# Attention restructured: projections two batches ahead, row maxima one, 64-row halves of the matmul array, the bf16 split on GpSimd, maxima placed by DMA, one ring of PSUM banks

## The chip, the cores and the metric

One core of one Trainium2 chip runs the whole program: TensorE (PE in the rows; PEld is its weight load), VectorE (DVE), ScalarE (ACT), GpSimd (POOL), SyncE (SP, which issues DMAs) and the DMA queues. The metric is device microseconds of one execution. Half a per cent, some 3 us, is about what a measurement of this kernel can tell from no change.

## The reference

One hybrid layer over 4 batches of 256 tokens, 256 wide: a state-space block, a mixture of experts, attention, the experts again. The change is in attention alone:

```python
q = (x @ wq.T)...            # 32 heads of width 8
k, v = ...                   # 8 heads of width 8, each used by 4 query heads
q, k = _apply_rope(q), _apply_rope(k)
scores = einsum('bhtd,bhsd->bhts', q, k) / sqrt(8) + causal mask
y = einsum('bhts,bhsd->bhtd', softmax(scores), v)
x = x + y.reshape(B, T, D) @ wo.T
```

## The kernel before

The stages run one behind the other: `ssd_stage`, `ffn_stage` (ffn1), `attention_stage`, `ffn_stage` (ffn2). In each, every engine runs its own list of instructions in order, and semaphores tie them; nothing is reordered at run time.

Attention takes a batch as two tiles t of 128 tokens. A tile goes through a *front* and then through *scores*. The front: transposes of the normalised x (`xnT`), the projection (`qkv`), rotation, and a split of q and k into three bf16 parts each so that bf16 matmuls keep the precision (rows `qs`, `ks`: 64 wide per head, six products of parts, and three columns for the row maximum). Transposed, they are `kT`/`kz` and `qTa`. `max0` (t = 0) and `max1` (t = 1) compute scores with queries on partitions, add the mask `hide`, and VectorE reduces each PSUM bank to row maxima `top`; the negated maximum, again split in three, is written into `qs`, and all query rows are transposed once more (`qTb`). In the score pass keys lie on partitions, and the maximum's columns subtract it inside the matmul, so that ScalarE's `Exp` reads PSUM directly (`att_probs`, L867). A batch has 24 such blocks, in *slots* g: a matmul over 128 rows against `kz`, in which the other head of the pair is zero (L939), a mask matmul in 16 of them (L943), the exponential, and for every four slots the weighting with V (L958). Behind that come the division (`o`), `yT` and the output projection `wo` in bank `ot`.

The table `FRONT` says at which slot each piece of the front of a batch stands; `SEQ` sorts them, and `GO[g]` is what each engine does in slot g. Pieces go through four PSUM banks `pf`; a piece waits for the taker (ACT or DVE) of the piece four before it. Slots of batch b are counted from batch b-1's first score, so the front of batch 1 runs within the scores of batch 0, and so on. All of rotation and split is on VectorE (L748 to L776). GpSimd makes `rstd` alone, and clears tables at the start.

Of the kernel before, what the change touches and what calls it, by code (L numbers as in the profile page):

```python
# [8 lines left out]
BF16 = mybir.dt.bfloat16  # L9
# [563 lines left out]
def attention_stage(nc, x, W, tag):  # L573


    with ExitStack() as ctx:
# [10 lines left out]
        SB, FB, LAG, QUAD = 2, 4, 1, 4  # L587
        PB = 2 * QUAD - 1
        meanvar = W["meanvar"]
        rstd = sb("rstd", [P, TS])  # L590
        vareps = sb("vareps", [P, TS])
# [5 lines left out]
        qs = sb("qs", [P, TS, H, ROWS], BF16)  # L597
        ks = sb("ks", [P, TS, HKV, ROWS], BF16)
        qTa = sb("qTa", [P, G * REP, L], BF16)
        qTb = [sb(f"qTb{i}", [P, G, REP, L], BF16) for i in range(2)]  # L600
        kz = [sb(f"kz{i}", [P, G, HALF, L], BF16) for i in range(2)]
        V = [sb(f"V{i}", [P, TS, HKV, 32]) for i in range(3)]
# [7 lines left out]
        identb = sb("identb", [P, P], BF16)  # L610
        hide = sb("hide", [P, HALF, P], BF16)
# [38 lines left out]
        SLOTS = range(-1, B * NU + LAG + 4)  # L650
# [4 lines left out]
        def two_to_a_slot(first, count):  # L655
            return [first + m // 2 for m in range(count)]


# [3 lines left out]
            ("xnT", 0, "act", [-1], [5], [-2], [-3]),  # L662
            ("xnT", 1, "act", [-1], [5], [0], [-2]),
            ("qkv", 0, "dve", [-1], [6], [-1], [-1]),
            ("qkv", 1, "dve", [-1], [8], [4], [1]),
            ("kT", 0, "act", [-1], [8], [1], [1]),
# [1202 lines left out]
```

## Time and profile before

| what | us |
|---|---|
| median of 3 runs (lowest, highest) | 621.68 (619.49, 622.69) |
| the profiled execution: time | 623.39 |
| the profiled execution: span of the instructions | 621.6 |
| attention, from its first instruction (293.8) to ffn2's first (491.7) | 197.9 |
| of it ahead of the first exponential | 33.8 |

The span is 1.8 us shorter than the time of the same execution; the rest lies outside the instructions. Times in rows count from the span's start. Matmul durations hold the passage through the array; for how long one holds the next up, compare starts.

### The profile page before, as it was taken

What the parts mean: (1) busy time and instruction counts of PE and PEld (TensorE: products, weight loads), DVE (VectorE), ACT (ScalarE), POOL (GpSimd) and SP (SyncE); (2) the same over time, 40 slices, a digit from 0 to 9 for tenths busy, and PEclk for the clock granted to TensorE, in tenths of its full rate; (3) what the DMA queues carried; (4) which work ended last, traced back from release to release, by engine and by line L of the source; (5) the groups of instructions that cost most, each with busy time, mean ns of one, the idle gap of its engine ahead of it and who ended that gap; (6) DMA issues with size and microseconds to landing.
All of it is one profiled execution on the core that took longest, in us unless ns stands there. A gap on an engine that the chain in (4) does not pass through costs nothing. (4 is left out here: it accounts for less than half of the span.)

```text
span 621.6 us, 10785 instructions
## 1 busy us (share of the span) xinstructions
PE 517.1 (83%) x4132; PEld 294.9 (47%) x4132; DVE 311.6 (50%) x793; ACT 273.6 (44%) x470; POOL 155.1 (25%) x152
## 2 busy tenths in 40 slices
PE   4988998886599999991568898997987599999991
PEld 3754565533455656540244545545432255656551
DVE  4556778865352222215759686866823343222222
ACT  1756464631231751220156856666666232752110
POOL 6662558574105320005200000000000105320005
PEclk9989999998599999996679998998999899999997
DMA  6005232320492221002000000000000002231004
GB/s 228 1 23 158 85 128 72 131 93 13 181 410 107 86 78 51 18 26 69 0 2 1 1 1 1 2 0 1 1 1 1 1 1 78 89 98 43 25 27 135
DMA packets 24566, 38.32 MB, mean 62 GB/s; under 512 B 4544, under 2 KB 20672, under 8 KB 23488
## 3 DMA queue, kind: packets, MB, share of 16 engines
q1 hardware_dynamic: 22976, 33.38, 15.6%
q0 software_dynamic: 1536, 4.20, 2.1%
q8 instruction: 36, 0.59, 0.4%
q14 instruction: 18, 0.15, 0.1%
HBM read 25.63 MB, written 9.83 MB: 57 GB/s over the span
## 5 line engine op out<-in xcount | busy, mean ns | idle before, releaser
L867 ACT ACTIVATE att_probs<-att_sT 128x512 f32<-128x512 f32 x96 | 56.2, 598 | 34.9 <-PE att_sT L943 28.3
L457 PE MATMUL ffn_pd<-down_sb,ffn_hT 128*128 128x256 f32 x256 | 61.3, 382 | 2.8 <-ACT ffn_hT L401 2.7
L442 PE MATMUL ffn_gu<-gate_up_sb,ffn_xgT 128*128 128x512 f32 x128 | 58.3, 598 | 0.0
L442 PE MATMUL ffn_gu<-gate_up_sb,ffn_xnT 128*128 128x512 f32 x128 | 57.8, 594 | 0.0
L396 ACT ACTIVATE ffn_sg<-ffn_gu 128x512 f32<-128x512 f32 x36 | 21.7, 602 | 73.1 <-PE ffn_gu L442 61.1
L457 PEld LDWEIGHTS ffn_pd<-down_sb,ffn_hT 128*128 128x128 f32 x256 | 46.4, 190 | 13.9 <-issue 5.3
L252 DVE COPY ffn_xgT<-ffn_px 128x256 f32<-128x256 f32 x20 | 8.5, 425 | 77.5 <-PE ffn_px L531 77.5
L401 ACT ACTIVATE ffn_hT<-ffn_pt 128x512 f32<-128x512 f32 x36 | 21.5, 598 | 57.7 <-PE ffn_pt L554 57.7
L258 DVE TENSOR_TENSOR ffn_h<-ffn_sg,ffn_gu 128x512 f32<-128x512 f32 x36 | 24.7, 685 | 43.9 <-ACT ffn_sg L396 43.9
L780 DVE TENSOR_REDUCE att_top<-att_pf 128x2 f32<-128x512 f32 x64 | 40.5, 683 | 7.3 <-PE att_pf L928 6.9
L225 POOL DMA_INDIRECT ffn_yback<-slots_y,ffn_slot x16 | 15.5, 971 | 111.1 <-DMA slots_y<-ffn_yout 106.8
L939 PE MATMUL att_sT<-att_qTb,att_kz 128*128 128x512 bf16 x96 | 36.6, 386 | 5.5 <-ACT att_probs L867 3.0
L442 PEld LDWEIGHTS ffn_gu<-gate_up_sb,ffn_xnT 128*128 128x128 f32 x128 | 23.1, 190 | 23.8 <-issue 23.8
L442 PEld LDWEIGHTS ffn_gu<-gate_up_sb,ffn_xgT 128*128 128x128 f32 x128 | 23.0, 190 | 23.3 <-issue 23.0
L1230 POOL TENSOR_TENSOR ssd_spread<-ssd_dAq,for_ssd_sb 128x512 f32<-128x512 f32 x32 | 33.5, 1050 | 1.7 <-PE ssd_pseg L1614 0.9
L703 POOL TENSOR_TENSOR att_rstd<-att_vareps,common_sb 128x2 f32<-128x2 f32 x4 | 2.8, 702 | 115.6 <-DVE att_vareps L715 115.6
L1310 DVE SCALAR_TENSOR_TENSOR ssd_conv<-ssd_pf,for_ssd_sb,ssd_conv 128x255 f32<-128x255 f32 (+2 forms) x60 | 26.1, 476 | 10.2 <-ACT ssd_conv L1452 9.5
L213 POOL DMA_INDIRECT slots_x<-ffn_xscaled,ffn_slot x16 | 18.6, 1162 | 45.2 <-DVE ffn_xscaled L335 40.9
L1493 ACT ACTIVATE ssd_pseg<-ssd_pseg 128x512 f32<-128x512 f32 x32 | 17.1, 580 | 24.8 <-PE ssd_pseg L1614 24.6
L778 DVE TENSOR_REDUCE att_top<-att_pf 128x4 f32<-128x512 f32 x32 | 20.9, 686 | 13.7 <-PE att_pf L923 13.3
L220 POOL TENSOR_TENSOR ffn_rest_h<-ffn_rest_sg,ffn_rest_up 128x512 f32<-128x512 f32 x14 | 17.8, 1269 | 38.7 <-ACT ffn_rest_up L381 38.7
L958 PE MATMUL att_po<-att_probs,att_V 128*32 128x512 f32 x192 | 25.6, 605 | 1.2 <-ACT att_probs L867 1.1
(292 smaller groups left out, 1035.3 us busy)
## 6 DMA issues: line engine op xcount, KB each, us to landing
gate_up_sb<-gate_up SPq DMA_DIRECT2D x6, 1024.0 KB, 4.9
down_sb<-down SPq DMA_DIRECT2D x1, 4096.0 KB, 20.9
gate_up_sb<-gate_up SPq DMA_DIRECT2D x1, 3072.0 KB, 11.0
ffn_xg<-slots_x SPq DMA_DIRECT2D x20, 128.0 KB, 2.0
slots_y<-ffn_yout SPq DMA_DIRECT2D x20, 128.0 KB, 1.7
slots_x<-zeros SPq DMA_DIRECT2D x1, 2176.0 KB, 8.8
gate_up_sb<-ssd_xdt SPq DMA_DIRECT2D x128, 16.0 KB, 1.8
ffn_rest_x<-slots_x SPq DMA_DIRECT2D x14, 128.0 KB, 2.2
```

Source lines behind the costliest of these rows:

```text
L258: dve.tensor_tensor(h[u][:, :], sg[u][:, :], gu[u][:, FI:], ALU.mult).then_inc(h_ready, 1)
L396: act.activation(sg[u][:, :], gu[u][:, 0:FI], ACT.Silu).then_inc(silu_ready, 1)
L401: act.activation(hT[(u + 1) % 2][:, :, :], pt[:, :].rearrange("p (k n) -> p k n", k=KF), ACT.Copy).then_inc(hT_ready, 1)
L442: mm = pe.matmul(gu[u][:, cols], lhsT(k), W["gate_up"][:, e, k, cols], start=(k == 0), stop=(k == KD - 1))
L457: mm = pe.matmul(pd[:, 0:D], hT[u][:, k, :], W["down"][:, e, k, :], start=(k == 0), stop=(k == KF - 1))
L778: dve.tensor_reduce(top[:, 0, 4 * m:4 * m + 4], src[:, :].rearrange("p (h s) -> p h s", h=4), AX.X, ALU.max).then_inc(tk, 1)
L780: dve.tensor_reduce(top[:, 1, 2 * m:2 * m + 2], src[:, :].rearrange("p (h s) -> p h s", h=2), AX.X, ALU.max).then_inc(tk, 1)
L867: act.activation(probs[g % PB][:, :], sT[g % SB][:, :], ACT.Exp).then_inc(probs_ready, 1)
L939: mm = pe.matmul(sT[g % SB][:, :], kz[b % 2][:, kv // 2, kv % 2, sbk * P:(sbk + 1) * P], qTb[b % 2][:, kv // 2, :, tt * P:(tt + 1) * P], s ...
L958: pe.matmul(po[32 * (kv % 4):32 * (kv % 4) + 32, :], V[b % 3][:, sbk, kv, :], probs[u % PB][:, :], start=(sbk == 0), stop=(sbk == tt)).the ...
L1230: pool.tensor_tensor(spread[c % 4][:, :, :], dAq[:, c % CPT, c // CPT, :].unsqueeze(2).broadcast_to([P, HG, Q]), C["tri"].unsqueeze(1).bro ...
L1310: ins = dve.scalar_tensor_tensor(conv[:, m, k:], src[:, i * L:(i + 1) * L - k], C["conv_w"][:, m * TAPS + PAD - k:m * TAPS + PAD - k + 1], ...
```

## The change

Attention alone, with four small loads of tables (`swapped_sb`) behind those in ffn1.

- The query rows are transposed once (`qT`). The three parts of the maximum are transposed by themselves (`rows`, 96 x 128), copied by ScalarE, and six DMAs put them into rows 48 to 50 and 112 to 114 of `qT`.
- `kz` with its zeros becomes `kT`. A pair of heads is two matmuls over 64 rows each, into two banks: in the maxima (L992) and in the scores (L1015). The masks are matmuls over 64 rows as well (L998 with 64 output partitions, L1024).
- Rotation and split run on GpSimd, but for the first tile of batch 0. ScalarE copies the projection from PSUM into `raw` for it.
- Scores go by pairs of slots over three banks `sT`; weighting is three slots behind its score (LAG 3).
- `o`, `yT` and `wo` are pieces in the ring of four banks, 3, 4 and 6 slots behind the end of their group. `ot` is gone.
- For batches 2 and 3 `xnT` and `qkv` stand about 10 to 14 slots before the first score of the batch ahead of theirs, the maxima in that batch's scores. `rstd` is computed once for all tiles.

```diff
-        SB, FB, LAG, QUAD = 2, 4, 1, 4
-        PB = 2 * QUAD - 1
+        SB, FB, LAG, QUAD = 3, 4, 3, 4
+        PB = 8
...
-            ("xnT", 0, "act", [-1], [5], [-2], [-3]),
-            ("qkv", 0, "dve", [-1], [6], [-1], [-1]),
+            ("xnT", 0, "act", [-5], [-5], [-14]),
+            ("qkv", 0, "act", [-5], [-4], [-11]),
...
+        def split(eng, own, done, b, t):
+
+            q, k = qs[b % 2][:, t], ks[b % 2][:, t]
+            if TS * b + t >= 1:
+
+                eng.wait_ge(q1_copied, min(TS * b + t, TS))
+            eng.tensor_copy(parts[:, 0, :], ropeA[:, :]).then_inc(done, own.step())
...
+                    pool.wait_ge(*take_no(place("qkv", b, t, 0)))
+                    pool.wait_ge(parts_ready, TS * b + t)
+                    if b >= 3:
+
+                        pool.wait_ge(pv_done, (b - 2) * NU)
+                    pool.tensor_copy(V[b % 3][:, t, :, 0:HD], raw[:, QK:QKV].rearrange("p (h d) -> p h d", d=HD)).then_inc(split_step, own.step())
+                    rotate(pool, own, split_step, raw, t)
+                    pool.wait_ge(split_step, own.n)
+                    pool.tensor_tensor(ropeA[:, :], ropeA[:, :], ropeB[:, :], ALU.add).then_inc(raw_used, 1)
+                    pool.wait_ge(raw_used, TS * b + t)
+                    split(pool, own, split_step, b, t)
...
+                if kind == "qkv":
+                    if TS * b + t >= 2:
+                        act.wait_ge(raw_used, TS * b + t - 1)
+                    act.activation(raw[:, :], src[:, 0:QKV], ACT.Copy).then_inc(tk, 1)
...
+                    sp.wait_ge(*take_no(place("rows", b, t, 0)))
+                    for r in range(3 * HALF):
+                        row = ROWS * (r % HALF) + TYPES * HD + r // HALF
+                        sp.dma_start(qT[b % 2][row:row + 1, :, t * P:(t + 1) * P],
+                                     max_rows[G * REP * r:G * REP * (r + 1), t, :]).then_inc(max_rows_placed[t], 16)
...
+                    for w in range(per):
+                        pair = m // 2 * per + w
+                        for half in range(HALF):
+                            rows = slice(ROWS * half, ROWS * half + ROWS)
+                            pe.matmul(banks[half][:, w * width:(w + 1) * width], qT[b % 2][rows, pair, t * P:(t + 1) * P],
+                                      kT[b % 2][rows, pair // REP, 0:width], start=(w == 0), stop=False)
+                    for c in range(2):
+                        for half in range(HALF):
+                            rows, part = slice(ROWS * half, ROWS * half + ROWS), slice(ROWS * c, ROWS * c + ROWS)
+                            out = banks[half][part, :].rearrange("p (w s) -> p w s", w=per)[:, :, t * P:(t + 1) * P]
+                            mm = pe.matmul(out, identb[c != half][rows, part], hide[c != half][rows, :].unsqueeze(1).broadcast_to([ROWS, per, P]), start=False, stop=True)
...
+            def score_pair(g):
+                if g + HALF > SB:
+                    pe.wait_ge(probs_ready, g + HALF - SB)
+                banks = [sT[(g + half) % SB] for half in range(HALF)]
+                for half in range(HALF):
+                    rows = slice(ROWS * half, ROWS * half + ROWS)
+                    mm = pe.matmul(banks[half][:, :], kT[b % 2][rows, kv // 2, sbk * P:(sbk + 1) * P],
+                                   qT[b % 2][rows, REP * (kv // 2):REP * (kv // 2) + REP, tt * P:(tt + 1) * P], start=True, stop=(sbk < tt))
```

On TensorE, in the midst of a batch, before (L927 and L928 are `max1` and its mask, L939 and L943 a score and its mask, L958 the weighting of four blocks):

```order
L939 MATMUL att_sT<-att_qTb,att_kz 128x512
L943 MATMUL att_sT<-att_identb,att_hide 128x512
L927 MATMUL att_pf<-att_kz,att_qTa 128x512
L928 MATMUL att_pf<-att_hide,att_identb 128x2x128
L958 MATMUL att_po<-att_probs,att_V 32x512 x4
```

The same stretch of work now (L992 and L998 are `max1` and its masks, L1015 and L1024 a pair of scores and their masks, L1040 the weighting):

```order
L1015 MATMUL att_sT<-att_qT,att_kT 128x512 x2
L1024 MATMUL att_sT<-att_identb,att_hide 128x4x64 x4
L992 MATMUL att_pf<-att_kT,att_qT 128x256 x4
L998 MATMUL att_pf<-att_hide,att_identb 64x2x128 x4
L1040 MATMUL att_po<-att_probs,att_V 9x512 x4
```

Four matmuls of 64 rows and four masks of 64 rows now stand where two matmuls of 128 rows with their masks stood, and between instructions the shape of the array's block changes: 64 rows by 128 columns, 64 by 64, 128 by 32, whole. Counted over the whole list, the shape changes 58, 48, 43 and 27 times from the first score of batches 0 to 3 on; before it was 12 times a batch, in and out of L958.

GpSimd, from the stage's start; before, these were all its rows in attention:

```order
L703 TENSOR_TENSOR att_rstd<-att_vareps,common_sb 128x2 [waits att_var_ready]
L707 MEMSET att_kz 128x2048
L708 MEMSET att_V 128x16x23
L707 MEMSET att_kz 128x2048
L708 MEMSET att_V 128x16x23 x2
L703 TENSOR_TENSOR att_rstd<-att_vareps,common_sb 128x2 [waits att_var_ready] x3
```

Now one tile, of batch 0, t = 1, of seven alike (the other six have one row more, a copy of 128 x 32 x 24 ahead of L747):

```order
L770 COPY att_V<-att_raw 128x8x8 [waits att_parts_ready,att_taken_by_act]
L722 TENSOR_TENSOR att_ropeA<-att_raw,for_att_sb 128x320
L723 TENSOR_TENSOR att_ropeB<-att_raw,for_att_sb 128x160
L724 TENSOR_TENSOR att_ropeB<-att_raw,for_att_sb 128x160
L773 TENSOR_TENSOR att_ropeA<-att_ropeA,att_ropeB 128x320 [waits att_split_step]
L732 CAST att_parts<-att_ropeA 128x320 [waits att_q1_copied,att_raw_used]
L734 TENSOR_TENSOR att_ropeB<-att_ropeA,att_parts 128x320 [waits att_split_step]
L736 CAST att_parts<-att_ropeB 128x320 [waits att_split_step]
L738 TENSOR_TENSOR att_parts<-att_ropeB,att_parts 128x320 [waits att_split_step]
L747 COPY att_qs<-att_parts 128x32x16 [waits att_parts_ready]
L748 COPY att_qs<-att_parts 128x32x8
L750 COPY att_ks<-att_parts 128x8x24
L751 COPY att_ks<-att_parts 128x8x16
L753 COPY att_ks<-att_parts 128x8x8 [waits att_split_step]
L770 COPY att_V<-att_raw 128x8x8 [waits att_parts_ready,att_taken_by_act]
```

The whole rotation and split moved here from VectorE, with waits between the steps.

ScalarE ahead of the first exponential now (L895 takes `xnT`, L899 the projection into `raw`, L881 writes q's first part, L901 `kT`, L904 `qT`, L909 the maxima's rows):

```order
L895 ACTIVATE att_xnT<-att_pf 128x2x128 [waits att_front_in_psum] x2
L899 ACTIVATE att_raw<-att_pf 128x384 [waits att_front_in_psum]
L895 ACTIVATE att_xnT<-att_pf 128x2x128 [waits att_front_in_psum] x2
L881 ACTIVATE att_qs<-att_parts 128x32x24 [waits att_tables_ready,att_parts_ready]
L901 ACTIVATE att_kT<-att_pf 128x4x128 [waits att_front_in_psum]
L904 ACTIVATE att_qT<-att_pf 128x8x128 [waits att_front_in_psum] x2
L899 ACTIVATE att_raw<-att_pf 128x384 [waits att_raw_used,att_front_in_psum] x2
L881 ACTIVATE att_qs<-att_parts 128x32x24 [waits att_tables_ready,att_parts_ready]
L901 ACTIVATE att_kT<-att_pf 128x4x128 [waits att_front_in_psum]
L904 ACTIVATE att_qT<-att_pf 128x8x128 [waits att_front_in_psum] x2
L909 ACTIVATE att_max_rows<-att_pf 96x128 [waits att_front_in_psum]
```

The two L899 in one row are batch 1's projection: the second waits until GpSimd has rotated batch 1's first tile, and the rows behind it stand behind that wait.

## Rows read from the trace of the kernel before

**Rows 1.** The stretches of attention (start:end, then length), and each engine in them.

```profile
293.80:327.60 33.80, 19.21 (x111) 11.61 (x112) 22.02 (x57) 11.69 (x15) 5.96 (x7) 0.67 0.00 1
327.60:372.20 44.60, 38.52 (x270) 20.64 (x268) 34.88 (x87) 27.87 (x45) 0.69 (x1) 1.00 0.00 1
372.20:415.80 43.60, 39.60 (x288) 22.26 (x287) 31.68 (x85) 29.47 (x46) 0.69 (x1) 0.96 0.00 1
415.80:456.40 40.60, 36.31 (x256) 19.23 (x254) 28.68 (x74) 26.29 (x41) 0.00 (x0) 0.96 0.00 1
456.40:484.90 28.50, 22.69 (x118) 7.56 (x118) 7.47 (x26) 17.44 (x32) 0.00 (x0) 1.00 0.00 1
```

**Rows 2.** In order of time, start of batch 0: start, duration, instruction.

```profile
323.71 1.05 PE L914 MATMUL att_pf<-att_identb,att_qs 128*128 128x128 bf16 x16 [2.53 <-DVE att_qs L791]
...
324.60 0.38 PE L927 MATMUL att_pf<-att_kz,att_qTa 128*128 128x512 bf16 x1
...
324.81 0.27 PE L928 MATMUL att_pf<-att_hide,att_identb 128*128 128x256 bf16 x1
...
324.92 0.38 PE L927 MATMUL att_pf<-att_kz,att_qTa 128*128 128x512 bf16 x1
```

**Rows 3.** The same view in the state-space block, with blocks of the array.

```profile
50.30 1.09 PE L1614 MATMUL ssd_pseg<-ssd_spread,for_ssd_sb 32*32 32x512 f32 x16
51.32 1.06 PE L1628 MATMUL ssd_pyo<-ssd_xmid,ssd_cboff 128*32 128x512 f32 x8
52.20 1.44 PE L1639 MATMUL ssd_pyd<-gate_up_sb,ssd_mixes 128*32 128x32 f32 x128
```

**Rows 4.** The same view, later.

```profile
98.09 1.06 PE L1628 MATMUL ssd_pyo<-ssd_xmid,ssd_cboff 128*32 128x512 f32 x8
99.09 1.12 PE L1633 MATMUL ssd_pst<-ssd_S,ssd_CT 128*128 128x512 f32 x2
```

**Rows 5.** Who waited for whom from 327 to 455: total, times, longest.

```profile
PEld att_pf L904 <- issue: 3.8, 3, 1.8
...
PEld att_ot L970 <- ACT att_oT L877: 2.7, 4, 1.9
...
PEld att_ot L977 <- DVE att_y L802: 2.2, 3, 0.9
...
PEld att_pf L894 <- issue: 2.0, 2, 1.7
...
PEld att_sT L939 <- ACT att_qTb L859: 1.8, 1, 1.8
```

**Rows 6.** The larger group of reductions: busy, mean ns, idle time before them.

```profile
L780 DVE TENSOR_REDUCE att_top<-att_pf 128x2 f32<-128x512 f32 x64 | 40.5, 683 | 7.3 <-PE att_pf L928 6.9
```

**Rows 7.** Groups of GpSimd by line and form.

```profile
L220 POOL TENSOR_TENSOR ffn_rest_h<-ffn_rest_sg,ffn_rest_up 128x512 f32<-128x512 f32 x14 | 17.8, 1269 | 38.7 <-ACT ffn_rest_up L381 38.7
...
L707 POOL MEMSET att_kz<- 128x2048 bf16 x2 | 3.6, 1794 | 0.0
L209 POOL TENSOR_TENSOR ffn_rstd<-ffn_vareps,common_sb 128x8 f32<-128x8 f32 x2 | 3.3, 1644 | 86.1 <-DVE ffn_vareps L231 86.1
```

**Rows 8.** In order of time, the start of attention.

```profile
294.84 4.97 DVE L721 TENSOR_SCALAR att_xn<-x,meanvar_sb,att_rstd 128x256 f32<-128x256 f32 x2 [0.84 <-POOL att_rstd L703]
...
298.61 0.74 POOL L708 MEMSET att_V<- 128x368 f32 x2
...
303.76 0.49 DVE L748 TENSOR_TENSOR att_ropeA<-att_pf,for_att_sb 128x320 f32<-128x320 f32 x1 [2.68 <-PE att_pf L898]
...
307.79 0.17 DVE L776 COPY att_ks<-att_parts 128x64 bf16<-128x64 bf16 x1
```

**Rows 9.** In order of time, later in that stretch.

```profile
327.30 0.73 DVE L721 TENSOR_SCALAR att_xn<-x,meanvar_sb,att_rstd 128x256 f32<-128x256 f32 x2 [0.81 <-POOL att_rstd L703]
...
336.04 1.46 PE L898 MATMUL att_pf<-qkv_sb,att_xnT 128*128 128x384 f32 x4
```

**Rows 10.** DMA issues on the page: KB each, us to landing.

```profile
gate_up_sb<-ssd_xdt SPq DMA_DIRECT2D x128, 16.0 KB, 1.8
```

More of the change, by code:

```diff
@@ L679, in attention_stage @@
-        SEQ = [(kind, nb, t, m, who, g + (max(nb, 1) - 1) * NU)
-               for nb in range(B) for kind, t, who, *slots in FRONT for m, g in enumerate(slots[min(nb, 3)])]
+            ("xnT", 0, "act", [-5], [-5], [-14]),
+            ("xnT", 1, "act", [-5], [-5], [-10]),
+            ("qkv", 0, "act", [-5], [-4], [-11]),
+            ("qkv", 1, "act", [-5], [-4], [-8]),
+            ("kT", 0, "act", [-4], [3], [-2]),
+            ("qTa", 0, "act", [-4, -4], [3, 4], [-1, 0]),
+            ("max0", 0, "dve", pairs_at(-3, 0, 8), pairs_at(5, 1, 8), pairs_at(2, 2, 8)),
@@ new lines, in attention_stage @@
+            ("kT", 1, "act", [-3], [6], [7]),
+            ("qTa", 1, "act", [-3, -3], [6, 7], [8, 9]),
+            ("rows", 0, "act", [-2], [17], [11]),
+            ("max1", 1, "dve", pairs_at(-1, 1, 16), pairs_at(13, 1, 16), pairs_at(11, 1.5, 16)),
+            ("rows", 1, "act", [6], [26], [25]),
+        ]
+        SEQ = [(kind, nb, t, m, "dve" if (kind, nb, t) == ("qkv", 0, 0) else who, g + (max(nb, 1) - 1) * NU)
+               for nb in range(B) for kind, t, who, *slots in FRONT for m, g in enumerate(slots[min(nb, 2)])]
@@ L695, in place, with odd_half, in_no, _ @@
             return next(n for n, f in enumerate(SEQ) if f[:4] == piece)
+        def odd_half(n):
+            return SEQ[n][0] in ("max0", "max1") and SEQ[n][3] % 2 == 1
+        def in_no(n):
+            return odd_half_in_psum if odd_half(n) else front_in_psum, sum(odd_half(i) == odd_half(n) for i in range(n + 1))
         block = ctx.enter_context(nc.Block())
+        @block.sync
+        def _(sp):
+            for b in range(B):
+                for t in range(TS):
+                    sp.wait_ge(*take_no(place("rows", b, t, 0)))
[3 more added lines that the diff above has]
+                                     max_rows[G * REP * r:G * REP * (r + 1), t, :]).then_inc(max_rows_placed[t], 16)
@@ L913, in front @@
                         w = 8 * m + g
-                        mm = pe.transpose(out[:, g * P:(g + 1) * P], qs[:, t, 2 * w:2 * w + 2, :].rearrange("p h r -> p (h r)"), identb[:, :])
-                if kind == "max0":
+                        mm = pe.transpose(out[:, g * P:(g + 1) * P], qs[b % 2][:, t, 2 * w:2 * w + 2, :].rearrange("p h r -> p (h r)"), identb[0][:, :])
+                if kind in ("max0", "max1"):
+                    if n + 1 >= FB:
+                        pe.wait_ge(*take_no(n + 1 - FB))
@@ L1789, in load_behind @@
             sp.dma_start(for_att_sb[:, :], for_att).then_inc(att_loads, 16)
+            for i, table in enumerate((for_att, common)):
+                for half in range(2):
+                    rows, other = slice(ROWS * half, ROWS * half + ROWS), slice(ROWS - ROWS * half, P - ROWS * half)
+                    sp.dma_start(swapped_sb[rows, i, :], table[other, 0:P]).then_inc(att_loads, 16)
         W["late_loads"] = late_loads
```

389 lines of the change are left out of this document (188 added, 201 removed).

## The prediction

> **What bounds the kernel now.** I read the page first, then the view by stretches, then TensorE in order of time, then who waited for whom. The profiled execution took 623.39 us, 1.7 more than the median of 621.68; I make the sum against that execution, and take what it gives from the median.
>
> Attention has three parts [rows 1]. The start, to the first exponential, takes 33.8 us at a granted clock of 0.67. Batches 0 to 2, in which the next batch's front runs beside the scores, take 44.6, 43.6 and 40.6 us; TensorE is busy 36.3 to 39.6 us in each, VectorE 28.7 to 34.9, ScalarE 26.3 to 29.5. Batch 3 has scores alone: 28.5 us with TensorE at 22.7 and ScalarE at 17.4. So TensorE is the nearest bound in batches 0 to 2. In batch 3 nothing is full: a chain of score, exponential and weighting goes around between TensorE and ScalarE.
>
> What TensorE really needs is less than its busy time, which counts each matmul's passage. By starts [rows 2], a 512-column bf16 matmul holds the next up for 0.21 us (324.60 to 324.81), one of 256 columns for 0.11 (324.81 to 324.92), and a 128-column transpose with its weight load for 0.056 (16 from 323.71 to 324.60). Per batch before: scores 24 + 16 masks at 0.21 are 8.4 us; `max0` 16 pairs of two 256-column matmuls 3.5; `max1` 16 times (0.21 + 0.11) 5.1; transposes of q, 64, 3.6. That is 20.6 us, of 43.6. The rest of TensorE's list (weighting, projection, `o`, `yT`, `wo`, `kT`) stays.
>
> **What TensorE saves.** Two things decide it: whether the halves run side by side, and what it costs to change the shape of the block.
>
> Side by side: L1614 is 8 f32 matmuls of 512 columns, in 32-row blocks, two row groups to each column group and two banks. All 8 take 1.02 us (50.30 to 51.32) [rows 3]; a single one over the whole array (L1633, in two passes) shows 1.12 [rows 4]. Blocks in different rows, writing different banks, thus run together. I take this for the 64-row halves. Scores: 12 pairs at 0.21 and, in the 8 masked pairs, two halves of 256 columns, 0.22: 4.3 us. `max0`: 32 matmuls of 128 columns, paced by their weight loads at 0.056, 1.8, and 4 masks of four quarters of 512 columns at 0.21, 0.85. `max1`: 32 of 256 columns, side by side or paced by the loads, 1.8; 8 masks at 0.11, 0.9. Transposes, 34 at 0.056, 1.9. Sum 11.6 us, **9.0 us less per batch**. If the quarters of a mask run only two at a time, 1.7 us of it go.
>
> Changes of shape: L1628 holds the next up for 0.88 us where that has the same shape (51.32 to 52.20) [rows 3], and for 1.00 where it has another (98.09 to 99.09) [rows 4], 0.12 more. Weight loads that can't be drawn ahead may show as well: the transposes step by 0.056 with one each [rows 2], so 0.18 with one and 0.23 with those of both halves. Per change 0.12 to 0.23; I take 0.15, nearer the measured one. The change adds 46, 36, 31 and 15 changes in the four batches: **6.9, 5.4, 4.7 and 2.3 us**. That eats more than half of the saving.
>
> Net in batch 0, in whose slots both its own `max1` and batch 1's stand: -9.0 - 2.4 + 6.9 = -4.5. Batch 1: -9.0 + 5.4 = -3.6. Batch 2: -9.0 + 4.7, and the projection of a next batch, which is done a batch earlier, two tiles of L898 at 1.46 us with their passage [rows 9], about -2.8 with `xnT`'s transposes and without the passage: -7.1. Together **-15.2 us**.
>
> **Waits of TensorE.** In the three batches the weight loads waited for the split on VectorE (`kT`, L904) 3.8 us, for the normalised x (L894) 2.0, for the second set of query rows (L939 behind `qTb`) 1.8, and for `o` and its division (L970, L977) 4.9 [rows 5]. The first three go, since the projection is done a batch or more ahead; I count half of the last, because `o`, `yT` and `wo` now stand 3, 4 and 6 slots behind. That is -10. New ones come: the maxima of batch 0's second tile stand in slot 6, and its scores begin in slot 8. Between lie VectorE's two last reductions and four small steps (2.2 us), a transpose, a copy, and DMAs which land in 1.8 us [rows 10]. TensorE stands for the first part in slot 6 and for the second in slot 8: +4.5. Net **-5.5 us**.
>
> **VectorE, ScalarE.** VectorE loses seven tiles of rotation and split (L748 at 303.76 to L776 at 307.96 [rows 8], 4.2 us each), ScalarE four 1.0 us copies per batch and the two for `kz`'s second half, against two projection copies. Both come to some 23 or 24 us a batch, below TensorE's 30 to 35. That is hidden.
>
> **GpSimd.** It shows no such operation. A tile has 1600 elements per partition in two-input steps and 2624 in copies. Two inputs cost 1269 ns for 512 [rows 7], 2.5 ns each: 4.0 us. Copies cost between the 0.88 ns of a memset (1794 ns for 2048) and the 2.5: 2.3 to 6.6. So 6.3 to 10.6 us, and with the waits between steps I take 9.5. Two tiles a batch are 19 of some 37 us, and a tile has nine slots, 13 us, from its projection to its transposes: hidden, with 3 us to spare.
>
> **The start.** `rstd` for eight tiles costs 0.9 us more (1644 ns [rows 7] against 0.7), but the memsets are gone that held VectorE's first two instructions to 4.97 us (they ended at 299.8, when GpSimd's last memset had, at 299.35 [rows 8]; elsewhere the two take 0.73 [rows 9]). So the first projection is 3.2 us earlier. This is lost again in a ring: ScalarE's copy of batch 1's second projection waits for GpSimd to finish tile 1 of batch 0 and to rotate the next, and its bank is the one that the third and fourth piece of `max0` need. GpSimd begins at 304, has rotated by 307, waits for q's first part until about 309, splits in 5.5 and rotates again in 3.2: 318. From there six reductions of 0.68 [rows 6], the small steps 1.0, transposes and copies 1.2, a DMA with its issue 2.3 and the score 0.5 lead to 327 or 328; the first exponential stands at 327.6 before. **+0.6 us.**
>
> **Batch 3.** Four slots cost 28.5/6 = 4.75 us. Now they hold two pairs (0.21 + two thirds of 0.22 each, 0.7 in all), one weighting (0.88), a share of `o`, `yT` and `wo` (1.0) and 27/6 changes of shape (0.7): 3.3, against ScalarE's 17.4/6 = 2.9 [rows 1]. With two blocks begun together and weighting three slots behind I take 3.6: 21.5 us, **-7 us**.
>
> Sum: -15.2 - 5.5 + 0.6 - 7 = -27.1 us, from 623.4 to 596.3 for an execution like the profiled one; from the median, rounded, **594 us**.
>
> **A rule against a row.** VectorE's two instructions stood while GpSimd went through five memsets in a row [rows 8]: not one instruction long, but until GpSimd stopped. If that holds for the two normalisations and eight small steps that VectorE does per batch beside GpSimd, each can wait for a chain of up to five copies, some 3 us: half of ten such waits are 15 us, VectorE comes to 38 us in batches 0 to 2, and bounds them at about 3.5 us more each. Only one of those steps is of the form seen to wait, and GpSimd pauses between its steps, so I leave it out of the sum and price it as a rival. The Trainium skill (SBUF — State Buffer, "Who interferes with whom") says that VectorE and GpSimd lock a shared pair of ports for one instruction, and that reductions never take it. By that rule a wait ends with GpSimd's instruction under way, and the sum stays at 594 us.
>
> **Rivals.**
> 1. *VectorE shut out*, as above: +10, **604 us**. For it: [rows 8]. Against: reductions, 15 of VectorE's 23 us, would have to be untouched.
> 2. *GpSimd late.* At 14 us a tile instead of 9.5, the start grows by 4, and batch 1's second tile comes at 344, when slot 6 wants it at about 340; later tiles take the slots they have: +10 to +14, **606 us**. For it: short strided copies, which no row shows. Against: even 2.5 ns for each element gives 10.6.
> 3. *GpSimd as the bound, slower than before.* Two tiles a batch at T us, beside a start in which about two tiles lie on the path: from T = 17 on the gain is used up (the start +12, batch 0 +15); at 20, **640 us**. For and against as in 2.
> 4. *Halves one behind the other.* Then TensorE's pieces come to some 22.7 us a batch against 20.6, and the changes of shape come on top with 5.7: +7.8 in each of batches 0 to 2, less 5.5 of waits and 3 in batch 3: **637 us**. L1614 [rows 3] speaks against it.
> 5. *Changes of shape hidden* by weight loads drawn ahead: 15 us less, but VectorE and ScalarE near 24 hold the batches from about 30 us on: **582 us**. Against: [rows 4].
>
> **How the numbers follow.** My forecast 0.46, rival 1 0.10, rival 2 0.14, rival 3 0.09, rival 4 0.04, rival 5 0.14; 0.03 for neither. The likeliest alone reaches from 585 (changes at 0.12, all waits of `o` gone) to 604 (0.23, mask quarters two at a time). The range 8 in 10 takes in rivals 1, 2 and 5: 576 to 613. Faster by over 0.5% (3 us, about what a measurement of this kernel can tell from no change): 0.84. Slower: 0.12, rivals 3 and 4 but for their mild ends. Between: 0.04.
>
> **What would show it.** In the changed kernel: L992's two halves starting within 0.06 us and not lengthening each other; about 0.15 us between the last matmul of one shape and the first of the next; GpSimd's rows L770 to L753 at about 9.5 us a tile; L899's second copy at about 318 and the first exponential at 327 to 329; batches of about 41, 37, 30 and 21.5 us. It would be wrong if GpSimd's copies cost over 4 ns an element, if the granted clock of the batches, 0.96 to 1.00 now [rows 1], fell to the start's 0.67 because TensorE stands more often, or if the ring of four banks, which now holds `o`, `yT` and `wo` too, makes TensorE wait for a taker that is itself late.

## The result and the profile after

The changed kernel takes 587.66 us, median of 4 runs (587.21 to 588.99), beside 621.34 us for the kernel before on the same chip: **ratio 0.943, 95% interval 0.939 to 0.947**. The forecast was 594, in a range of 576 to 613. The profiled execution took 588.99 us, the highest of the four, with a span of 587.0.

First the view by stretches of the changed kernel, as [rows 1]: the start, batches 0, 1 and 2, and batch 3 with what lies behind it up to the next stage's first instruction on GpSimd, some 0.3 us behind that stage's very first (start:end, length, then each engine's busy time, the granted clock, DMA).

```profile
294.20:331.70 37.50, 20.86 (x131) 12.32 (x131) 17.74 (x47) 10.89 (x18) 24.05 (x42) 0.64 0.01 2
331.70:372.00 40.30, 36.08 (x356) 17.04 (x352) 30.30 (x58) 23.09 (x42) 14.11 (x28) 0.86 0.01 3
372.00:402.00 30.00, 29.23 (x301) 14.43 (x299) 22.27 (x49) 21.48 (x41) 15.64 (x31) 1.00 0.01 3
402.00:428.30 26.30, 24.81 (x269) 11.32 (x266) 19.65 (x43) 18.43 (x36) 3.13 (x7) 1.00 0.02 3
428.30:455.00 26.70, 20.04 (x145) 7.62 (x145) 10.03 (x36) 15.84 (x30) 0.00 (x0) 0.95 0.01 3
```

Here a batch is counted by its 24 exponentials. [rows 1] began batches 2 and 3 of the kernel before one and three exponentials early; counted alike, before has 33.8, 44.6, 44.5, 41.6 and, up to the next stage, 33.6 us. So the start became 3.7 us longer, batch 0 4.3 shorter, batches 1 and 2 14.5 and 15.3, the end 6.9: attention went from 198.1 to 160.8. What lies outside it grew by 2.7 us, 2.3 of them behind attention, where the first 60 us ran at a granted clock of 0.91 in place of 0.97. That belongs to this execution and not to the change: behind attention the kernel before takes 130.0 us, this execution 132.3, and the profiled executions of all ten variants of the changed kernel below 129.9 to 130.3.

TensorE in order of time, in batch 1 of the changed kernel, as [rows 2]: a masked pair of scores, a double piece of `max0`, and, further on, one of `max1`.

```profile
375.00 0.39 PE L1015 MATMUL att_sT<-att_qT,att_kT 64*128 64x512 bf16 x2
375.22 0.38 PE L1024 MATMUL att_sT<-att_identb,att_hide 64*128 64x256 bf16 x4
375.44 0.39 PE L992 MATMUL att_pf<-att_kT,att_qT 64*128 64x128 bf16 x8
375.76 0.41 PE L998 MATMUL att_pf<-att_hide,att_identb 64*64 64x512 bf16 x4
376.10 0.66 PE L954 MATMUL att_pf<-common_sb,att_oT 128*128 128x128 f32 x4
...
390.61 0.39 PE L992 MATMUL att_pf<-att_kT,att_qT 64*128 64x256 bf16 x4
390.93 0.30 PE L998 MATMUL att_pf<-att_hide,att_identb 64*64 64x256 bf16 x4
391.17 0.39 PE L1015 MATMUL att_sT<-att_qT,att_kT 64*128 64x512 bf16 x2
```

Read the steps from start to start. Two 512-column scores take 0.22 us together, four masks of 256 columns 0.22, eight 128-column matmuls 0.32, four 512-column masks 0.34; a `max1` piece takes 0.32 + 0.24. The halves lie side by side: their matmuls start within 0.01 us of each other, and one 512-column matmul alone holds the next up for 0.21 [rows 2].

The start of the changed kernel, in order of time, as [rows 8]:

```profile
317.53 0.49 ACT L899 ACTIVATE att_raw<-att_pf 128x384 f32<-128x384 f32 x1 [3.44 <-POOL att_ropeA L773]
...
325.12 4.29 SPq L713 DMA_DIRECT2D att_qT<-att_max_rows  x6
...
330.61 0.61 PE L1015 MATMUL att_sT<-att_qT,att_kT 64*128 64x512 bf16 x2 [4.56 <-DMA att_qT<-att_max_rows]
...
331.68 1.09 ACT L917 ACTIVATE att_probs<-att_sT 128x512 f32<-128x512 f32 x2 [5.29 <-PE att_sT L1024]
```

The second raw copy stands where it was forecast (318). The six DMAs, though, are issued one after another (the 4.29 us of their row are the six issues alone), and TensorE goes on 5.5 us after the first issue; 2.3 had been put in.

GpSimd in attention, groups by form as [rows 7], three of the fifteen that make up a tile:

```profile
L722 POOL TENSOR_TENSOR att_ropeA<-att_raw,for_att_sb 128x320 f32<-128x320 f32 x7 | 6.0, 861 | 0.0
L745 POOL COPY att_qs<-att_parts 128x768 bf16<-128x768 bf16 x6 | 4.9, 823 | 0.4
L736 POOL CAST att_parts<-att_ropeB 128x320 bf16<-128x320 f32 x7 | 3.2, 451 | 0.5
```

All fifteen come to 8.4 us a tile, 8.5 from start to end, and about 10 for the first two tiles, which wait between steps: 2.7 ns an element with two inputs, 1.1 to 1.4 in the larger copies.

### The profile page after: what moved, and what is told of

It is laid out like the page before. It is cut to its first block and busy times, and to the rows that moved or that the text cites. A ratio compares the mean times of both kernels' runs of the same rounds, so it can differ in the third digit from the quotient of the medians.

```text
span 587.0 us, 11174 instructions
## 1 busy us (share of the span) xinstructions
PE 491.5 (84%) x4268; PEld 275.2 (47%) x4268; DVE 284.8 (49%) x690; ACT 250.1 (43%) x455; POOL 204.7 (35%) x248
## 5 line engine op out<-in xcount | busy, mean ns | idle before, releaser
L917 ACT ACTIVATE att_probs<-att_sT 128x512 f32<-128x512 f32 x96 | 53.8, 599 | 24.2 <-PE att_sT L1024 16.1
L442 PE MATMUL ffn_gu<-gate_up_sb,ffn_xnT 128*128 128x512 f32 x128 | 60.2, 614 | 0.0
L842 DVE TENSOR_REDUCE att_top<-att_pf 128x2 f32<-128x512 f32 x64 | 40.1, 683 | 14.5 <-PE att_pf L998 13.9
L442 PEld LDWEIGHTS ffn_gu<-gate_up_sb,ffn_xnT 128*128 128x128 f32 x128 | 24.1, 199 | 26.1 <-issue 26.1
L1366 DVE SCALAR_TENSOR_TENSOR ssd_conv<-ssd_pf,for_ssd_sb,ssd_conv 128x255 f32<-128x255 f32 (+2 forms) x60 | 26.1, 477 | 11.6 <-ACT ssd_conv L1508 10.9
L1549 ACT ACTIVATE ssd_pseg<-ssd_pseg 128x512 f32<-128x512 f32 x32 | 17.1, 580 | 25.0 <-PE ssd_pseg L1670 24.8
L1015 PE MATMUL att_sT<-att_qT,att_kT 64*128 64x512 bf16 x96 | 19.6, 405 | 7.6 <-DMA att_qT<-att_max_rows 6.4
L992 PE MATMUL att_pf<-att_kT,att_qT 64*128 64x128 bf16 (+1 forms) x256 | 20.5, 263 | 5.7 <-ACT att_raw L899 2.6
L1040 PE MATMUL att_po<-att_probs,att_V 128*9 128x512 f32 x192 | 25.1, 595 | 0.2 <-ACT att_probs L917 0.2
```

The lines of the kernel that those rows point to most:

```text
L442: mm = pe.matmul(gu[u][:, cols], lhsT(k), W["gate_up"][:, e, k, cols], start=(k == 0), stop=(k == KD - 1))
L842: dve.tensor_reduce(pairs, src[:, :].rearrange("p (w s) -> p w s", w=2), AX.X, ALU.max).then_inc(tk, 1)
L917: act.activation(probs[g % PB][:, :], sT[g % SB][:, :], ACT.Exp).then_inc(probs_ready, 1)
L1040: pe.matmul(po[32 * (kv % 4):32 * (kv % 4) + HD + 1, :], V[b % 3][:, sbk, kv, :], probs[u % PB][:, :], start=(sbk == 0), stop=(sbk == tt)) ...
L1366: ins = dve.scalar_tensor_tensor(conv[:, m, k:], src[:, i * L:(i + 1) * L - k], C["conv_w"][:, m * TAPS + PAD - k:m * TAPS + PAD - k + 1], ...
```

## The experiments

All of them start from the changed kernel, but for one. The table gives the ratio to the kernel before, which ran on the same chip each time, and the parts of attention in the trace as above (us). The kernel before took 621.3 to 626.4 us on these chips, so experiments are best compared by the ratio and by the parts, not by their times. The edits are shown shortened.

| kernel | ratio (95%) | start | b 0 | b 1 | b 2 | rest | attention |
|---|---|---|---|---|---|---|---|
| before | 1 | 33.8 | 44.6 | 44.5 | 41.6 | 33.6 | 198.1 |
| changed | 0.943 (0.939–0.947) | 37.5 | 40.3 | 30.0 | 26.3 | 26.7 | 160.8 |
| halves in turn | 0.993 (0.989–0.998) | 40.6 | 57.1 | 36.5 | 32.3 | 27.0 | 193.5 |
| wide masks | 0.934 (0.927–0.941) | 38.1 | 38.6 | 29.8 | 26.7 | 27.3 | 160.5 |
| two raw copies | 0.940 (0.932–0.947) | 36.6 | 40.2 | 30.0 | 27.0 | 26.0 | 159.8 |
| two DMAs | 0.930 (0.923–0.937) | 35.3 | 38.8 | 29.9 | 25.8 | 25.8 | 155.7 |
| maxima early | 0.932 (0.923–0.940) | 37.4 | 38.0 | 30.0 | 26.9 | 27.0 | 159.3 |
| tail near | 0.953 (0.945–0.962) | 37.5 | 41.7 | 32.2 | 29.8 | 28.8 | 170.0 |
| split on VectorE | 0.975 (0.965–0.984) | 38.2 | 48.7 | 41.1 | 26.1 | 26.5 | 180.6 |
| weighting one slot behind | 0.962 (0.956–0.969) | 37.6 | 42.3 | 32.7 | 29.4 | 27.3 | 169.2 |
| before, memsets later | 0.993 (0.990–0.997) | 28.9 | 45.4 | 44.7 | 41.6 | 33.6 | 194.2 |
| four together | 0.925 (0.922–0.929) | 34.3 | 35.6 | 29.8 | 25.9 | 26.7 | 152.3 |
| start on VectorE | 0.922 (0.917–0.927) | 31.3 | 34.9 | 29.8 | 25.9 | 26.7 | 148.7 |

**Halves in turn.**

```diff
-for w in range(per):                  # then both masks, each: for half ...
-    for half in range(HALF):
+for half in range(HALF):              # all of a half's matmuls and masks
+    for w in range(per):              # (the scores of a pair likewise)
```

> The same matmuls on the same banks, in another order: in each piece of maxima and each masked pair of scores all of the first half's matmuls, then all of the second's, so that the two halves can hardly lie side by side. Theory (the halves ran side by side, and that is the larger part of the gain): by steps in the changed kernel a masked pair takes 0.44 us, a piece of max0 0.66 and of max1 0.54; in turn about 0.75, 1.2 and 1.1. That is 8 x 0.3 + 4 x 0.55 + 8 x 0.55 = 9 us per batch in batches 0 to 2, of which TensorE's waits take a little back, 2 in batch 3 and 2 in the start: 587.7 + 22 to 30, so 605 to 618 us. Rival (the gain came from the projections' earlier place and the shorter waits, and the halves run one behind the other as they stand): the order is then nothing to TensorE, and the time stays at 586 to 590.

Measured: 619.83 us, attention 193.5. Of a gain of 37.3 us in attention, this edit takes 32.7 back. In batch 1, at full clock, TensorE shows two pieces where there was one:

```profile
398.60 0.40 PE L1014 MATMUL att_sT<-att_qT,att_kT 64*128 64x512 bf16 x2
398.82 0.39 PE L1022 MATMUL att_sT<-att_identb,att_hide 64*128 64x256 bf16 x4
399.04 0.38 PE L992 MATMUL att_pf<-att_kT,att_qT 64*128 64x128 bf16 x4
399.35 0.40 PE L997 MATMUL att_pf<-att_hide,att_identb 64*64 64x512 bf16 x2
399.69 0.39 PE L992 MATMUL att_pf<-att_kT,att_qT 64*128 64x128 bf16 x4
400.01 0.40 PE L997 MATMUL att_pf<-att_hide,att_identb 64*64 64x512 bf16 x2
400.35 1.04 PE L1038 MATMUL att_po<-att_probs,att_V 128*9 128x512 f32 x8
```

A half of `max0` takes 0.31 + 0.34, so the piece 1.31 in place of 0.66. For the maxima that gives 4 x 0.65 + 8 x 0.55 = 7.0 us a batch, and batches 1 and 2 are 6.5 and 6.0 longer: the theory holds there, but not all of it is the halves. Each piece in turn also has two changes of shape more, 24 a batch, which at the 0.10 to 0.12 us of the next experiment are 2.4 to 2.9 of the 7.0. That the halves lay side by side is shown by the steps: four 128-column matmuls of one half take 0.31 here, as eight of both took before. The theory fails for the scores: a masked pair still takes 0.44. Where both halves' matmuls have one shape, they overlap in either order; where masks of another shape lie between, they do not. Batch 0 is 16.8 us longer, some 10 of it beyond the 7.0; there the clock differs, 0.68 on the mean in place of 0.86. Its windows:

```profile
334.00:338.00 4.00, 3.64 (x19) 1.36 (x20) 1.39 (x3) 1.08 (x2) 0.00 (x0) 0.50 0.00 0
...
366.00:370.00 4.00, 4.00 (x19) 1.29 (x18) 2.21 (x8) 1.93 (x4) 0.00 (x0) 0.50 0.00 0
370.00:374.00 4.00, 4.00 (x22) 1.76 (x19) 1.29 (x2) 1.68 (x3) 0.00 (x0) 0.75 0.00 0
```

From 334 to 370 TensorE ran at 1.2 GHz, though it was busy nearly all the time. The clock had been at half since 322, and TensorE had stood 3.9 us for the rows ahead of 334. So the 32.7 us hold a lower clock and added changes of shape besides the order.

**Wide masks.**

```diff
-out = banks[half][part, :]...   pe.matmul(out, identb[c != half][rows, part], ...)
+out = banks[half][:, :]...      pe.matmul(out, identb[c != half][rows, :], ...)
```

> The masks of the maxima use 64x128 blocks over the whole bank's rows (the columns beyond the quarter add zero) where they used 64x64 ones, so a piece has one shape, and no change of shape stands within it or behind it, before scores. What the masks stream doubles. Theory (a change of shape costs about 0.10 us, read from the steps 0.32 of L992 against 0.22 for two side by side, and 0.34 of L998 against 0.21): max1 goes from 0.54 us a piece to 0.22 + 0.22 = 0.44, max0 from 0.66 to 0.22 + 0.42 = 0.64, so -0.9 us a batch, -2 to -4 in all: 584 to 586 us. Rival (a change costs nothing, and the 0.32 and 0.34 are what these matmuls need): max1's piece becomes 0.32 + 0.23 or more, max0's 0.32 + 0.55, 0 to +1 us a batch: 588 to 591.

Measured: 585.03 us, but attention 160.5 against 160.8; of the 4.5 us between the two spans some 2.1 each lie ahead of and behind attention, where nothing was changed. TensorE, two pieces of `max1` in batch 1:

```profile
390.57 0.39 PE L992 MATMUL att_pf<-att_kT,att_qT 64*128 64x256 bf16 x4
390.80 0.38 PE L998 MATMUL att_pf<-att_hide,att_identb 64*128 64x256 bf16 x4
391.01 0.38 PE L1015 MATMUL att_sT<-att_qT,att_kT 64*128 64x512 bf16 x2
...
393.42 0.38 PE L998 MATMUL att_pf<-att_hide,att_identb 64*128 64x256 bf16 x4
393.84 0.39 PE L992 MATMUL att_pf<-att_kT,att_qT 64*128 64x256 bf16 x4
```

A piece takes 0.44 in place of 0.56, with twice the mask columns (0.11 us more): two changes of shape went, so one cost 0.10 to 0.12, as the theory had it. The time does not follow; batch 0 alone is 1.7 us shorter, at a granted clock of 0.97 in place of 0.86. Where a piece was shorter, TensorE stood for a bank instead (0.42 from 393.42 to the next, where 0.21 would do): VectorE needs 1.29 us for the two banks of a piece. In batches 1 and 2 TensorE and the ring of banks are about equally near. The Trainium skill (TensorEngine Tiling (Array Packing), "Key Properties") says that switching the tiling mode drains TensorE; the steps agree, with 0.10 to 0.12 us as its price here.

**Two raw copies.**

```diff
-raw = sb("raw", [P, QKV])
+raw = [sb(f"raw{i}", [P, QKV]) for i in range(2)]
-if TS * b + t >= 2: act.wait_ge(raw_used, TS * b + t - 1)
+if TS * b + t >= 3: act.wait_ge(raw_used, TS * b + t - 2)
```

> Two copies of the raw projection in place of one, so that ScalarE's copy of batch 1's second projection no longer waits for GpSimd (3.4 us idle, it went at 317.53). Theory (this ring holds the start back by 3 us): max0 goes on about 2.6 us earlier, at 315.5, and the first exponential stands at 328.5 to 329.5 in place of 331.7; later tiles keep their slots: 584 to 586 us. Rival (the start is set by VectorE's six reductions, the rows' DMAs and GpSimd's next tiles, so the time is given back in batch 0): first exponential above 331, or batch 0 longer by as much; 587 to 589.

Measured: 587.7 us, the start 36.6 in place of 37.5. The ring is gone (the second copy waits 1.6 us for its projection alone, and no more for GpSimd), but batch 1's two projections took 5.0 us in this execution, at a lower clock, in place of 3.3, and the maxima began 22.3 us after attention did, in place of 20.6. The last of eight reductions ends 28.0 us after attention's beginning, against 28.7. So without the ring the start gains 0.9 us, not 3: of the 2.6 that the theory gave, the slower projection took 1.7. Why it ran at half rate is not shown; it did so here, in four together, and once with a single copy (split on VectorE).

**Two DMAs.**

```diff
-for r in range(3 * HALF):             # one row of qT each
+for half in range(HALF):              # three rows of qT each
+    row, src = ROWS * half + TYPES * HD, 3 * G * REP * half
```

> The rows of the maxima are placed by two DMAs of three rows each in place of six of one row (the order of the rows in the transposed tile is changed for it). Theory (six issues in a row on SyncE's queue, 0.5 to 0.6 us each, are what made the rows late: from issue at 325.1 to landing 329.4, and TensorE stands for them at 330.6): two issues take 1.1 us in place of 3.5, the rows stand 2 us earlier, first exponential at 329 to 330, batch 0's second tile 2 us earlier too, and with TensorE standing less the clock falls less: 582 to 585 us. Rival (the landing of one DMA and the semaphores are what takes the time, or longer DMAs with three rows land as much later): 586.5 to 589.

Measured: 582.94 us, attention 155.7, 5.1 less. The start:

```profile
327.26 19.57 SPq L713 DMA_DIRECT2D att_qT<-att_max_rows  x4
...
330.56 0.61 PE L1015 MATMUL att_sT<-att_qT,att_kT 64*128 64x512 bf16 x2 [2.37 <-DMA att_qT<-att_max_rows]
```

The row holds the DMAs of two tiles; the first issue is the one that counts here. From it to the score it is 3.3 us in place of 5.5; the start falls by 2.2, batch 0 by 1.5. The theory stands: the issues in a row were what was late. (The 329.4 in it is the end of the sixth issue, not a landing, and the two issues take 1.7 us, not 1.1.)

**Maxima early.**

```diff
-max1, batch 0: pairs_at(-1, 1, 16)             rows 1: [6]
+max1, batch 0: [-1] * 8 + pairs_at(0, 1, 8)    rows 1: [4]
```

> Batch 0's first four pairs of maxima of its second tile stand in the slot ahead of the first scores (there TensorE stands for the rows of the first tile, 326 to 330.6), the other four in the next four slots, and their rows are transposed in slot 4 in place of 6. Theory (batch 0 is longer than batches 1 and 2 because the second tile's rows come late: TensorE stands about 5 us around 343 to 349, and then runs at half rate until about 354): the rows are placed before slot 8 comes, the stop goes, and batch 0 takes 34 to 37 us in place of 40.3: 582 to 585 us. Rival (batch 0's slots are as full with the pieces moved, and VectorE's reductions, 1.29 us a pair, set when the rows are ready wherever they stand): 586.5 to 590.

Measured: 583.33 us (579.5 to 587.7), attention 159.3, batch 0 38.0 in place of 40.3. The stop at slot 8 is gone, but TensorE now stands 1.1 us for VectorE at 340 and 1.2 for ScalarE at 342, and runs at half rate from 344 to 348. About half of what the theory gave: both were at work.

**Tail near.**

```diff
-"o" e + 3, "yT" e + 4, "wo" e + 6
+"o" e + 2, "yT" e + 3, "wo" e + 4
```

> The pieces o, yT and wo stand 2, 3 and 4 slots behind the end of a quad in place of 3, 4 and 6 (one slot less between each and the copy or division that it needs). Theory (the longer distance took waits from TensorE, which I had put at half of 4.9 us in three batches): it stands for oT, y and yT again, +0.3 to 0.6 us at each of 4 quads and 2 tiles a batch: batches 1 and 2 about 1 us longer each, 589 to 592 us. Rival (TensorE's waits went for other reasons, the earlier projection above all, and the pieces' place costs nothing): 586.5 to 588.5.

Measured: 595.28 us, attention 170.0. The waits for the division from 331 to 435, first of the weight loads, then of the matmuls behind them:

```profile
PEld att_pf L959 <- DVE att_y L828: 5.6, 4, 1.7
...
PE att_pf L959 <- DVE att_y L828: 4.3, 3, 1.5
```

Batches 0 to 2 are 1.4, 2.2 and 3.5 longer, the rest 2.1: 9.2 us. Right in kind, two to three times the size: the division stands in VectorE's list behind reductions of 1.29 us a pair, so one slot less costs up to 1.7 a time.

**Split on VectorE.**

```diff
-"dve" if (kind, nb, t) == ("qkv", 0, 0) else who
+"dve" if kind == "qkv" and (nb, t) not in ((0, 1), (1, 0), (1, 1)) else who
```

> Rotation and split of batches 2 and 3, which lie beside batches 0 and 1, are done by VectorE straight from the bank (4.2 us a tile, with q's first part about 4.9), not by GpSimd; those of batch 1 and of batch 0's second tile stay on GpSimd. ScalarE saves two copies of 0.49 a batch. Theory (the move to GpSimd pays only where VectorE is near its bound): VectorE has 30.3 us of batch 0's 40.3 and 22.3 of batch 1's 30.0; with 9.8 more it comes to 40 and 32, and the reductions stand behind 4.9 us of split: batch 0 +2 to 4, batch 1 +3 to 5, 592 to 597 us. Rival (VectorE has room, and its share costs nothing while TensorE is the bound): 586 to 589.

Measured: 607.37 us, attention 180.6. TensorE in order of time:

```profile
397.01 0.44 PE L949 MATMUL att_pf<-common_sb,att_xn 128*128 128x128 f32 x2
399.90 0.66 PE L962 MATMUL att_pf<-common_sb,att_y 128*128 128x128 f32 x2 [2.45 <-DVE att_y L831]
401.10 0.61 PE L995 MATMUL att_pf<-att_kT,att_qT 64*128 64x256 bf16 x4 [0.53 <-DVE att_top L845]
```

Batches 0 and 1 are 8.4 and 11.1 us longer with two tiles of split each, although VectorE is busy for only 37.9 of 48.7 and 29.1 of 41.1 us, so they miss the 2 to 4 and 3 to 5 of the theory. VectorE was not full: the division that TensorE waits for stood behind a whole tile of split. In batch 1 TensorE stands 2.5 us for it and later 3.0 us for the addition to `x`, behind the other tile's split; after the first stop the granted clock is 0.50 (400 to 404 us), and 0.83 in the batch in place of 1.00. How stops and clock share the 11.1 us was not separated.

**Weighting one slot behind.**

```diff
-SB, FB, LAG, QUAD = 3, 4, 3, 4
+SB, FB, LAG, QUAD = 3, 4, 1, 4
```

> The changed kernel with the weighting of a quad one slot behind its last scores, as in the kernel before, in place of three; o, yT and wo keep their distance to the weighting. Theory (the distance is the greater part of what batch 3 gained, and part of the waits that batches 1 and 2 lost): TensorE then stands for the last exponential of each quad, 0.6 us and what lies ahead of it on ScalarE, about 1 us at 6 quads a batch where nothing else covers it: batch 3 +4 to 6, batches 0 to 2 +2 to 4 each, 598 to 606 us. Rival (three banks of scores and pairs begun together cover it; the distance of the weighting is nothing to TensorE): 587 to 590.

Measured: 598.6 us, attention 169.2. Batches 0 to 2 are 2.0 to 3.1 longer, as expected; batch 3 and the rest only 0.6, not 4 to 6. There the rival holds; that three score banks and pairs are what covers the distance is argued, not tested.

**Before, memsets later.** The kernel before, with one wait ahead of GpSimd's memsets.

```diff
 if b == 0:
+    pool.wait_ge(xn_ready, TS)
```

> The kernel of before, with one wait added on GpSimd: its five memsets (4.7 us) begin when VectorE's two normalisations of batch 0 are done. Theory (the memsets were what held these two instructions to 4.97 us): the two take 0.73, the first projection begins 3 to 4 us earlier, and what VectorE does next (copies and memsets of tables, 3 us) is held in their place; the first exponential comes 1 to 4 us earlier: 617.5 to 620.5 us beside 621.3. Rival (the two wait for something else, or the memsets hold the next instructions as long, and kz's are late for its copies): no change, 620.5 to 623.

Measured: 620.47 us, the start 28.9 in place of 33.8.

```profile
296.97 0.74 DVE L722 TENSOR_SCALAR att_xn<-x,meanvar_sb,att_rstd 128x256 f32<-128x256 f32 x2 [0.84 <-POOL att_rstd L703]
...
297.77 2.02 POOL L708 MEMSET att_kz<- 128x2048 bf16 x1 [0.83 <-DVE att_xn L722]
298.10 0.48 DVE L728 MEMSET att_qs<- 128x512 uint32 x1
```

The two normalisations take 0.74 in place of 4.97 [rows 8] (4.66 of them in the first alone, through all five memsets), and nothing is held in their place. So this side effect of the change, leaving out the memsets, was worth 4.9 us of its start; the changed start is longer than this one by 8.6.

**Four together, and the start on VectorE.** The second adds to the first: batch 0's second tile is split by VectorE, and batch 1's second projection stands behind `max0`.

```diff
+"dve" if kind == "qkv" and nb == 0 else who       # and GpSimd begins with batch 1
-("qkv", 1, "act", [-5], [-4], [-8])
+("qkv", 1, "act", [-5], [-3], [-8])
```

> The four single edits in one kernel: masks of the maxima in 64x128 blocks, two raw copies, two DMAs for the rows, and three pairs of batch 0's maxima ahead of its first scores (the others in slots 0 to 4, their rows in slot 5). Theory (each takes another stop from the same path, so they add): attention took 160.8 us in the changed kernel, 160.5, 159.8, 155.7 and 159.3 with one of them; together 160.8 - 0.3 - 1.0 - 5.1 - 1.5 = 152.9, so 579 to 582 us. Rival (the stops they take lie behind one another, and the start and batch 0 are set by VectorE's reductions and by the half rate of TensorE): not better than the two DMAs alone, 582 to 585.

> The same, and the second tile of batch 0 is rotated and split by VectorE too (4.2 us, while it waits for the first maxima anyway), after batch 1 is normalised; GpSimd begins with batch 1, whose second projection stands behind the maxima of batch 0's first tile. Theory (the start is long because the second tile of batch 0 takes 9 us on GpSimd, with batch 1's tiles behind it, and batch 1's projections stand ahead of the maxima): first maxima begin 1.5 to 3 us earlier, the first exponential comes 30 to 33 us after attention begins in place of 35.3 to 37.5, and batch 0 is no longer: 574 to 579 us. Rival (VectorE's reductions stand behind the split, or GpSimd's two tiles of batch 1 come too late for slots 3 and 6): the start is no shorter or batch 0 longer by as much, 579 to 584.

Measured: 579.16 and 575.92 us; attention 152.3 (152.9 expected) and 148.7. Both beat the changed kernel; the second has the lowest ratio here, 0.922, though its interval overlaps the first's. Its first exponential comes 31.3 us after attention begins, and batch 0 is granted the full clock.

```profile
324.50:359.40 34.90, 30.61 (x340) 16.39 (x335) 27.41 (x57) 22.99 (x41) 17.34 (x33) 1.00 0.01 3
```

## Why the forecast held, step by step

The sum was -27.1 us (621.68 less that is 594.6, which the forecast gives as 594); the profiled executions differ by 34.6 in span. By batch the forecast had 41, 37 and 30 us for batches 0 to 2; measured are 40.3, 30.0 and 26.3. For TensorE I take, for each kind of piece, the smallest step from its start to the next piece's, and sum this list over a stretch; what the stretch has beyond it are waits (lower clock among them). How much of a stretch is list and how much wait is good to some 2 us, as it depends on which pieces are taken as one kind.

- **TensorE's list**, forecast -15.2 in batches 0 to 2: it went from 34.9 + 37.1 + 31.3 to 28.5 + 26.9 + 22.3, **-25.6**. This is the term that was mis-sized most. The 0.15 us for a change of shape was the failing part: wide masks shows 0.10 to 0.12, near the 0.12 of the row it was read from, so the weight loads added to it don't show; 113 changes at 0.03 to 0.05 less are 3.4 to 5.7 us. `max0` was priced by the 0.056 of a weight load, 0.45 for eight; they take 0.32 with a change of 0.10 in it, so 0.9 us a batch less. Some 2 to 4 us I can't assign. That the halves run side by side, the base of it, holds by the steps above.
- **Waits**, forecast -5.5: 44.6, 44.5 and 41.6 less their lists are 9.7, 7.4 and 10.3, and now 11.8, 3.1 and 4.0: **-8.5**. The matmuls' own stops in these batches, summed over all rows of the view, went from 14.3 to 6.2 us, which agrees. The two longest before, then now (total, times, longest):

```profile
PE att_pf L922 <- ACT att_qTa L859: 2.1, 1, 2.1
PE att_pf L904 <- DVE att_ks L776: 1.9, 2, 1.2
```

```profile
PE att_pf L972 <- DVE att_max_parts L858: 1.9, 1, 1.9
PE att_sT L1015 <- DMA att_qT<-att_max_rows: 1.2, 2, 0.9
```

Batch 0 did get the new wait for its second tile's rows, and lost more by the clock, 0.86, which the forecast had not counted (start on VectorE, at full clock, has 34.9 us there). "Half of 4.9" for `o` and `y` was too little: no weight load of these pieces waits for `oT` or `y` any more. They wait 3.6 us for reductions instead, which free the ring's banks, and 0.5 of it reaches the matmuls. One slot nearer the waits come back, 7.1 us in these three batches. That the earlier projection took the waits for the split and the normalised x is read from their absence; no run puts it back.
- **VectorE, GpSimd hidden**: GpSimd's tile takes 8.4 us of work (9.5 forecast with its waits), VectorE has 30.3, 22.3 and 19.7 us (23 to 24 forecast), and batches 1 and 2 are at full clock with TensorE busy for 29.2 of 30.0 and 24.8 of 26.3 us. Hidden is right, but the move is not neutral: split on VectorE costs 19.8 us.
- **Start**, forecast +0.6: **+3.7**. The failing step is the DMA "with its issue 2.3": six issues in a row make 5.5 to the score. The ring of raw copies, which the step named, came at the time given, but taking it away gained 0.9 us.
- **Batch 3**, forecast -7: **-6.9** to the next stage. The size is right (its 24 exponentials take 19.2 us in place of 26.6, what lies behind them 0.5 more); of its causes, the tail's distance accounts for 2.1 and the weighting's for 0.6, the rest I did not separate.
- **Outside attention**, forecast 0: **+2.7**, with a lower clock behind it, in this execution alone.

Sum: -25.6 - 8.5 + 3.7 - 6.9 + 2.7 = -34.6. The mechanism held, and the time came out nearer than its terms: list and waits were 13.4 us better than forecast, start and the rest of the program 5.8 worse, and that these partly cancel is luck. Of the rivals, halves in series, GpSimd late (14 us a tile) and GpSimd as the bound are out; of VectorE shut out only small delays are seen (last section). Shape changes hidden (582) came nearest to the time, but not by its mechanism: a change shows its 0.10. The parts do not add: halves in turn costs 32.7, the split 19.8, the tail 9.2, the weighting 8.4, which is 70 us beside a gain of 37. None of these edits restores the kernel before, and each puts its stop into the same list of TensorE, with a lower clock in some of them, so they are no shares of the gain.

## What to carry to other kernels

Price a block-shape change by the step between neighbours, and check whether the engine that empties the banks can follow before buying a shorter stream. A long chain moved off an engine pays by what stood behind it, not by busy time: in split on VectorE that engine had 11 us free in batch 0 and still made TensorE wait. Several small DMAs on one queue cost their issues in a row on the way to the first use; join them where the layout allows.

## What was not expected of the hardware

The two halves' matmuls of one shape overlap even when all of one half are written ahead of the other's: 0.44 us for six, in both orders. In all 32 masked pairs of halves in turn the second half's score starts 0.01 us behind the first's, ahead of the first half's masks, though these stand before it in the kernel's list (the row of L1014 above holds both scores, that of L1022 all four masks). So "nothing is reordered at run time", as the section on the kernel before has it, does not hold for these matmuls in the trace.

Once at half rate, the clock could stay there for 36 us with TensorE busy for 91 to 100% of each 4 us (halves in turn, 334 to 370). What decides it no run here tells.

VectorE's small steps do lengthen beside GpSimd. In the last version, ahead of the rows of batch 0's first tile, and the first of them again in batch 0 with GpSimd idle:

```profile
317.14 0.79 POOL L738 TENSOR_TENSOR att_parts<-att_ropeB,att_parts 128x320 bf16<-128x320 f32 x1
317.18 0.86 DVE L852 TENSOR_SCALAR att_max_parts<-att_top 128x32 bf16<-128x32 f32 x1
318.00 0.82 POOL L745 COPY att_qs<-att_parts 128x768 bf16<-128x768 bf16 x1
318.06 0.80 DVE L854 SCALAR_TENSOR_TENSOR att_rest<-att_top,att_max_parts 128x32 f32<-128x32 f32 x1
...
318.90 0.57 DVE L856 CAST att_max_parts<-att_rest 128x32 bf16<-128x32 f32 x1
...
331.90 0.24 DVE L852 TENSOR_SCALAR att_max_parts<-att_top 128x32 bf16<-128x32 f32 x1
```

Each takes at most 0.62 us longer, less than the GpSimd instruction beside it (0.79 and 0.82). The rule of the Trainium skill that the prediction weighed (SBUF — State Buffer, "Who interferes with whom"), a lock for one instruction, agrees with these; the 4.97 us of [rows 8] it does not explain, and they went when the memsets did.
